# Attention scores and their maximum per node in one loop over the edges, with the split into 16-bit parts on GpSimd

## The chip, the cores and the metric

The kernel runs on one core of one Trainium2 chip. The metric is the device time of one execution in microseconds (us), as the median of several runs.

## The reference, cut to what matters

A graph network with four layers works on 3125 nodes of 256 features and 53,125 directed edges that are sorted by their target node. The change touches layer 1, graph attention with 8 heads of 32 features:

```
q, k, v = y @ Wq, y @ Wk, y @ Wv              # per node, 3125 x 256 each
e[edge, h]  = <q[dst, h], k[src, h]> * 32**-0.5
m[node, h]  = max over the node's edges of e  # and 0
p           = exp(e - m[dst])
out[node]   = sum p * v[src] / sum p          # per head
```

A later layer has a second graph of 32,768 edges (`by_dst3`), and layer 2 uses the first graph sorted by source (`by_src`). Both tables are built during the earlier layers, by scattering records into memory.

## The kernel before, in words

Edges are laid out in chunks of 128 edges (`EC`), each chunk belonging to one tile of 125 nodes; there are 440 chunks (`CH0`). Loops over the edges take four chunks a step (`BATCH`), so 110 steps, with four sets of buffers (`SLOTS`). The order on each engine is written out by hand. Every engine has its own program in a block, engines meet by semaphores, and a stage ends with a barrier over all engines. `done(st, b)` is the count that a semaphore has when step st - b is done; `with_ahead(st, n, ...)` does the work of step st + n inside step st. `edge_steps` makes a hardware loop with four steps in its body.

The stages in question follow each other:

- `edge_scores` (L703) makes the scores. GpSimd gathers, for each of the 128 edges of a chunk, one row of 512 numbers (key and value of the source node) from memory (`gather_rows`, L585: four gathers a step). VectorE makes a one-hot matrix per chunk (L601), TensorE turns it by a transpose in f32 (L694), ScalarE copies the turned one to SBUF (L752), TensorE multiplies it with the queries of the node tile, which spreads each node's query to its edges (L806). VectorE multiplies that with the gathered key (L779, 1024 columns a step) and sums over 32 columns (L783). SyncE writes the gathered value halves to memory in edge order (L734, `v_sorted`).
- `max0` sets the maxima to zero, a block of its own (L2742).
- `segment_max` (L817) makes the maxima. The scores of a step (128 edges x 32) are split into three bf16 parts by five small VectorE instructions (`split_steps`, L961 and L952), flipped by one TensorE transpose (L1017) and copied to SBUF by ScalarE (L882). ScalarE makes `away` = (lane - number of the edge's node)^2, so zero where node and edge belong together (L875). For each chunk TensorE adds, in PSUM, -1e30 times `away` (L1026, two banks of 512 columns) and the scores of each head spread over all 125 nodes (L1030, eight products with the matrices `select`). VectorE takes the maximum over the 128 edges for each of 8 heads (L972, 1024 columns a chunk) and merges it into the running maxima (L983, 8 columns). `ps` has two buffers of two banks, so a chunk's products wait for the reduction two chunks before. GpSimd builds `select` at the start (L903, L908) and then runs the stage's side program, which is `scatter` (L247): 166 scatters for `by_src` and 256 for `by_dst3`.
- `collect` loads the two scattered tables back into SBUF (L113, L119).
- `softmax_sum` (L1039) reads the sorted values, forms the exponentials and sums them per node. GpSimd has nothing to do in it.
- `turn_project` (out1), `network` (net1) and `gamma_norm` (ln1b) follow, with GpSimd idle in the network.

## Time and profile before

| | us |
|---|---|
| median of 3 runs | 7781.09 |
| lowest and highest run | 7780.2, 7792.99 |
| profiled execution, its own time | 7797.98 |
| profiled execution, its span | 7794.9 |
| TensorE busy | 5235.1 (67%) |
| VectorE busy | 4223.4 (54%) |
| GpSimd busy | 3334.1 (43%) |
| ScalarE busy | 1334.9 (17%) |

The span runs from the first instruction to the last. The shares are means over many stages that run one after the other, each with its own limit, so they do not tell what a change in one stage is worth. The stages of the change lie between 1693 us and 3377 us of the span.

### The profile page before, as it was taken

The numbers are of one execution on the slowest core, as the hardware profiler recorded it, in microseconds if no ns is written. First come the engines' busy times: TensorE is split into PE (matmuls) and PEld (weight loads), VectorE is DVE, ScalarE is ACT, GpSimd is POOL, SyncE is SP. The second block draws the span as 40 slices with busy tenths as digits, with TensorE's granted clock in tenths as the row PEclk, the third lists the DMA queues.
The fourth block names the chain that finished last, engine by engine and source line by source line (L and its number), as shares of the span: only waits on it lengthen the run. The fifth ranks groups of instructions, "written<-read, shape, count | busy, mean of one in ns | idle before, by whom it ended". The sixth has DMA issues, their size and how long they took to land. (4 is left out here: it accounts for less than half of the span.)

```text
span 7794.9 us, 103122 instructions
## 1 busy us (share of the span) xinstructions
PE 5235.1 (67%) x23864; PEld 3827.8 (49%) x23865; DVE 4223.4 (54%) x13812; ACT 1334.9 (17%) x4629; POOL 3334.1 (43%) x3531
## 2 busy tenths in 40 slices
PE   5775557966658779887798555693444336667965
PEld 3113335644545557755687334473333333446954
DVE  7895553066679989963211555315444332366632
ACT  0000002121113322222122100322001001232211
POOL 3717771037777730000112677004775772372013
PEclk6886777988889999967799777695555555676578
DMA  0003332349950003310354333101212111000035
GB/s 27 2 4 101 105 103 57 100 144 314 313 175 2 2 19 126 125 42 12 132 189 161 108 105 104 23 0 42 53 52 30 26 26 18 15 8 3 0 119 177
DMA packets 326954, 616.46 MB, mean 79 GB/s; under 512 B 93790, under 2 KB 211387, under 8 KB 316560
## 3 DMA queue, kind: packets, MB, share of 16 engines
q0 software_dynamic: 149360, 314.71, 15.5%
q1 hardware_dynamic: 177036, 299.40, 11.4%
q8 instruction: 61, 1.00, 0.1%
q14 instruction: 93, 0.76, 0.0%
q10 hardware_dynamic: 404, 0.59, 0.0%
HBM read 505.74 MB, written 108.70 MB: 79 GB/s over the span
## 5 line engine op out<-in xcount | busy, mean ns | idle before, releaser
L685 PE MATMUL sum_ps<-sum_rows,sum_oh 128*125 128x257 f32 (+1 forms) x1760 | 646.1, 531 | 514.9 <-DMA sum_rows<-z,sum_idx_s 240.0
L685 PEld LDWEIGHTS sum_ps<-sum_rows,sum_oh 128*125 128x125 f32 x1760 | 438.5, 261 | 721.7 <-issue 449.1
L972 DVE TENSOR_REDUCE max_top<-max_ps 125x8 f32<-125x1024 f32 (+1 forms) x720 | 726.2, 1009 | 42.4 <-PE max_ps L1030 32.3
L1026 PE MATMUL max_ps<-max_far,max_away 128*125 128x512 bf16 x1160 | 513.0, 442 | 242.3 <-DVE max_top L972 171.4
L585 POOL DMA_INDIRECT sum3a_rows<-z,sum3a_idx_s x440 | 416.9, 947 | 587.4 <-ACT sum3a_rec_s L571 454.2
L2170 POOL MEMSET disp_upto<- 125x125 f32 x3 | 0.6, 203 | 1426.3 <-ACTq L2167 1426.3
L247 POOL DMA_INDIRECT sorted_by_src<-graph_by_src_records,graph_by_src_row x416 | 430.5, 1035 | 386.0 <-POOLq L61 148.3
L1030 PEld LDWEIGHTS max_ps<-max_turned,max_select 128*125 128x125 bf16 x4640 | 485.7, 150 | 109.8 <-issue 30.0
L585 POOL DMA_INDIRECT scores_rows<-kv,scores_idx_s x440 | 417.7, 949 | 191.8 <-issue 124.6
L585 POOL DMA_INDIRECT sum3b_rows<-z2t,sum3b_idx_s x440 | 416.2, 946 | 189.7 <-issue 127.7
L1030 PE MATMUL max_ps<-max_turned,max_select 128*125 128x128 bf16 x4640 | 494.7, 234 | 0.0
L585 POOL DMA_INDIRECT sum_rows<-z,sum_idx_s x440 | 417.3, 948 | 156.0 <-issue 128.5
L585 POOL DMA_INDIRECT sum_rows<-y,sum_idx_s x440 | 418.0, 950 | 145.3 <-issue 126.1
L685 PE MATMUL sum3a_ps<-sum3a_rows,sum3a_oh 128*125 128x128 f32 x880 | 225.9, 437 | 342.8 <-DMA sum3a_rows<-z,sum3a_idx_s 314.7
L685 PE MATMUL sum3b_ps<-sum3b_rows,sum3b_oh 128*125 128x64 f32 x880 | 211.6, 421 | 353.6 <-DMA sum3b_rows<-z2t,sum3b_idx_s 311.9
L685 PEld LDWEIGHTS sum3a_ps<-sum3a_rows,sum3a_oh 128*125 128x125 f32 x880 | 195.0, 326 | 373.6 <-issue 326.2
L685 PEld LDWEIGHTS sum3b_ps<-sum3b_rows,sum3b_oh 128*125 128x125 f32 x880 | 193.0, 326 | 372.2 <-issue 175.9
L1229 PE MATMUL att_ps_a<-att_msg,att_oh 128*125 128x264 f32 (+1 forms) x1440 | 368.8, 401 | 4.1 <-DVE att_msg L1169 4.1
L1026 PEld LDWEIGHTS max_ps<-max_far,max_away 128*125 128x125 bf16 x1160 | 166.6, 144 | 334.5 <-DVE max_top L972 241.5
L665 DVE TENSOR_TENSOR l2g_acc<-l2g_acc,sum_ps 125x256 f32 x440 | 184.8, 420 | 229.7 <-PE sum_ps L685 182.0
L1229 PEld LDWEIGHTS att_ps_a<-att_msg,att_oh 128*125 128x125 f32 x1440 | 290.0, 249 | 33.7 <-issue 4.4
L665 DVE TENSOR_TENSOR l0g_acc<-l0g_acc,sum_ps 125x257 f32 x440 | 185.8, 422 | 217.9 <-PE sum_ps L685 170.3
(628 smaller groups left out, 11555.4 us busy)
## 6 DMA issues: line engine op xcount, KB each, us to landing
net1r_w<-in_L_ffn_W SPq DMA_DIRECT2D x64, 1024.0 KB
v_sorted<-scores_rows SPq DMA_DIRECT2D x110, 512.0 KB, 5.5
att_rows<-v_sorted SPq DMA_DIRECT2D x110, 512.0 KB
net_w<-in_L_ffn_W SPq DMA_DIRECT2D x60, 512.0 KB
net_w<-in_L_ffn_w SPq DMA_DIRECT2D x16, 1024.0 KB
out<-net1r_y SPq DMA_DIRECT2D x32, 256.0 KB, 6.4
out<-net_y SPq DMA_DIRECT2D x28, 256.0 KB, 4.0
sum_rows<-y,sum_idx_s POOLq DMA_INDIRECT x440
```

Of the source, the lines that this page charges most:

```text
L247: pool.indirect_dma_start(table.sorted_d, bass.IndirectOffsetOnAxis(ap=table.row[:, n:n + 1], axis=0), table.records[:, n * FIELDS:(n + 1) ...
L585: pool.indirect_dma_start(rows[st.slot][:].rearrange("p (u f) -> p u f", u=BATCH)[:, u, 0:width], None, table, bass.IndirectOffsetOnAxis(a ...
L665: nc.vector.tensor_tensor(to, to, ps[st.slot % 2][:, u * 512:u * 512 + wide], ALU.add).then_inc(added if last else adds, 1)
L685: ins = nc.tensor.matmul(ps[st.slot % 2][:, u * 512:u * 512 + wide], oh[st.slot][:, u * 128:u * 128 + P], rows[st.slot][:, u * wide:(u + 1 ...
L972: nc.vector.tensor_reduce(top[st.slot % 2][:, u * heads:(u + 1) * heads], ps[u % 2][:].rearrange("p (h e) -> p h e", e=EC), AX.X, ALU.max) ...
L1026: nc.tensor.matmul(ps[u % 2][:, bank * 512:(bank + 1) * 512], away[st.slot][:, u * 128:u * 128 + P], far[:], start=True, stop=False, skip_ ...
L1030: ins = nc.tensor.matmul(ps[u % 2][:, h * EC:(h + 1) * EC], select[:, at:at + P], turned[st.slot % 2][:], start=False, stop=h % 4 == 3, sk ...
L1229: nc.tensor.matmul(ps_a[:, u * 512:u * 512 + wide], oh[st.slot][:, u * 128:u * 128 + P], msg[st.slot][:, u * wide:(u + 1) * wide], start=T ...
L2170: nc.gpsimd.memset(upto[:], 1.0).then_inc(made, 1)
```

## The change

`edge_scores` and `segment_max` of layer 1 give way to one function, `score_max`, with one loop of 110 steps over the edges. (`segment_max` stays for a later layer.) `max0` stands before it.

- The one-hot matrices of VectorE and the f32 transposes go. `away`, which the maximum needs anyway, is transposed in bf16 (`swing`) and ScalarE makes the turned one-hot from it as relu(1 - away) (`unveil`).
- TensorE works on the maxima of step st and on the transposes and queries of step st + 3. The queries are made in two halves of two chunks, and so is VectorE's product with the keys (512 columns each). VectorE's sum stays one instruction of 1024 columns and writes to a small buffer, from which ScalarE copies to `scores`.
- The split into three bf16 parts is done by GpSimd in four instructions (`cut`), once a step, ahead of the four gathers of the step four later.
- The scatters leave the loop: 166 + 210 of them run beside `softmax_sum`, the other 46 beside `network`. `collect` moves behind the network.

```
+        ps = [s.ps(f"ps{u}", [P, heads * EC]) for u in range(2)]
+        ps_q = [s.ps(f"ps_q{h}", [EC, 2 * D]) for h in range(2)]
+        ps_t, ps_p = s.ps("ps_t", [P, 1024], BF16), s.ps("ps_p", [128, 1024], BF16)
...
+                def cut(st):
...
+                    pool.wait_ge(scored, done(st))
+                    pool.sem_inc(go, 1)
+                    pool.wait_ge(flipped, done(st, 2))
+                    pool.sem_inc(go, 1)
+                    nc.gpsimd.tensor_copy(part[0], val).then_inc(splits, 1)
+                    pool.wait_ge(splits, 3 * st.k + 1)
+                    pool.sem_inc(go, 1)
+                    pool.wait_ge(split, done(st, 1))
+                    pool.sem_inc(go, 1)
+                    nc.gpsimd.tensor_tensor(left, val, part[0], ALU.subtract).then_inc(splits, 1)
+                    pool.wait_ge(splits, 3 * st.k + 2)
+                    pool.sem_inc(go, 1)
+                    nc.gpsimd.tensor_copy(part[1], left).then_inc(splits, 1)
+                    pool.wait_ge(splits, 3 * st.k + 3)
+                    pool.sem_inc(go, 1)
+                    nc.gpsimd.tensor_tensor(part[2], left, part[1], ALU.subtract).then_inc(split, 1)
+
+                def gather(st):
+                    pool.wait_ge(staged, 2 * st.k + 2)
+                    pool.sem_inc(go, 1)
+                    pool.wait_ge(multiplied[1], done(st, SLOTS))
+                    pool.sem_inc(go, 1)
+                    pool.wait_ge(saved[st.slot], 16 * (st.turn + 1))
+                    pool.sem_inc(go, 1)
+                    for u in range(BATCH):
+                        pool.indirect_dma_start(rows[st.slot][:].rearrange("p (u f) -> p u f", u=BATCH)[:, u, :], None, kv_table,
...
+                for k in range(SLOTS):
+                    gather(Step(0, k))
+                nc.gpsimd.memset(select[:], 0.0).then_inc(selects, 1)
...
+                with pool.Fori(1, loops) as i:
+                    for r in range(SLOTS):
+                        cut(Step(i - 1, r))
+                        gather(Step(i, r))
...
+            @block.scalar
...
+                def body(st):
+                    with_ahead(st, 3, steps, make)
+                    with_ahead(st, 3, steps, unveil)
+                    with_ahead(st, 1, steps, keep)
+                    store(st)
+                    with_ahead(st, 6, steps, stage)
...
+            @block.vector
...
+                def total(st):
+                    dve.wait_ge(multiplied[0], done(st))
+                    dve.wait_ge(multiplied[1], done(st))
+                    dve.wait_ge(stored, done(st, SLOTS))
+                    dve.wait_ge(split, done(st, SLOTS))
...
+                def body(st):
+                    tiles = tiles_of(nc, dve, mybir.EngineType.DVE, blk, st)
+                    reduce(st, 0)
+                    with_ahead(st, 2, steps, lambda x: multiply(x, 1))
+                    reduce(st, 1)
+                    merge(st, 0, tiles[0])
+                    with_ahead(st, 2, steps, total)
+                    reduce(st, 2)
+                    merge(st, 1, tiles[1])
+                    reduce(st, 3)
+                    merge(st, 2, tiles[2])
+                    with_ahead(st, 3, steps, lambda x: multiply(x, 0))
+                    merge(st, 3, tiles[3])
...
+            @block.tensor
...
+                def highest(st, u):
+                    if u == 0:
+                        pe.wait_ge(kept, done(st))
+                        pe.wait_ge(aways, done(st))
+                    pe.wait_ge(reduced[(u + 2) % BATCH], done(st, 1 if u < 2 else 0))
...
+                def body(st):
+                    third = st.ahead(3, steps)
+                    highest(st, 0)
+                    if third is not None:
+                        swing(third)
+                        tiles = tiles_of(nc, pe, mybir.EngineType.PE, blk, third)
+                    highest(st, 1)
+                    highest(st, 2)
+                    if third is not None:
+                        queries(third, 0, tiles)
+                    with_ahead(st, 1, steps, flip)
+                    highest(st, 3)
+                    if third is not None:
+                        queries(third, 1, tiles)
...
-                    edge_scores(nc, c, "scores", kv_d, q, rec_d, blk_d, CH0, heads, hd ** -0.5, scores, v_sorted)
                     vector_steps(nc, "max0", lambda step, V: step(V.memset(best[:], 0.0)))
-                    segment_max(nc, c, "max1", scores, heads, heads, rec_d, blk_d, CH0, best, None, None,
-                                [(by_src, SRC_AT[4], C0 - SRC_AT[4]), (by_dst3, 0, C3)])
-                    collect(nc, "collect", [by_src, by_dst3])
-                    softmax_sum(nc, c, "att1", heads, hd, rec_d, blk_d, CH0, attended, best, heads, v_sorted, scores, None, False)
+                    score_max(nc, c, "scores", kv_d, q, rec_d, blk_d, CH0, heads, hd ** -0.5, scores, v_sorted, best)
+                    softmax_sum(nc, c, "att1", heads, hd, rec_d, blk_d, CH0, attended, best, heads, v_sorted, scores, None, False,
+                                [(by_src, SRC_AT[4], C0 - SRC_AT[4]), (by_dst3, 0, DST3_AT)])
...
-                            I["L1_gnn_ffn_b2"], c["ones"], y)
+                            I["L1_gnn_ffn_b2"], c["ones"], y, side=[(by_dst3, DST3_AT, C3 - DST3_AT)])
+                collect(nc, "collect", [by_src, by_dst3])
```

`swing` is four bf16 transposes, `queries(st, h)` two products of 256 columns in f32, `flip` one bf16 transpose. `make`, `stage`, `keep` and `reduce` do what they did in `segment_max`. `DST3_AT` is 210, `SRC_AT[4]` is 250, `C0` 416 and `C3` 256.

## Rows read from the trace of the kernel before

**Rows 1.** Busy time by stretch (scores, maxima, projection): us, busy and count, clock, DMA.

```profile
1690.00:2262.00 572.00, 355.20 (x1320) 274.74 (x1320) 378.72 (x660) 89.25 (x330) 417.66 (x440) 0.82 0.94 303
2284.00:2895.00 611.00, 486.33 (x4499) 359.59 (x4497) 594.24 (x1415) 185.11 (x749) 402.45 (x420) 1.00 0.02 2
...
3378.00:3470.00 92.00, 89.72 (x221) 55.73 (x222) 42.42 (x147) 20.42 (x62) 0.00 (x0) 0.50 0.02 6
```

**Rows 2.** Groups by line in 2284 to 2895 us (maxima): busy, mean | idle before.

```profile
L972 DVE TENSOR_REDUCE max_top<-max_ps 125x8 f32<-125x1024 f32 x440 | 534.6, 1215 | 11.0 <-issue 9.1 <-PE max_ps L1030 1.7
L247 POOL DMA_INDIRECT sorted_by_dst<-model_by_dst_records,model_by_dst_row x256 | 245.9, 961 | 79.8 <-issue 79.8
```

**Rows 3.** Timeline of VectorE in the maxima: start, duration, instruction.

```profile
2511.28 1.22 DVE L972 TENSOR_REDUCE max_top<-max_ps 125x8 f32<-125x1024 f32 x1 [0.40 <-issue]
...
2888.00 1.22 DVE L972 TENSOR_REDUCE max_top<-max_ps 125x8 f32<-125x1024 f32 x1
...
2889.13 0.15 DVE L983 TENSOR_TENSOR l1e_best<-l1e_best,max_top 125x8 f32 x1
2889.21 1.23 DVE L972 TENSOR_REDUCE max_top<-max_ps 125x8 f32<-125x1024 f32 x1
```

**Rows 4.** Groups by line in 1690 to 2262 us (scores).

```profile
L585 POOL DMA_INDIRECT scores_rows<-kv,scores_idx_s x440 | 417.7, 949 | 191.8 <-issue 124.6 <-ACT scores_rec_s L571 62.6 <-DMA v_sorted<-scores_rows 4.3
...
L779 DVE SCALAR_TENSOR_TENSOR scores_prod<-scores_ps_q,scores_rows 128x1024 f32<-128x1024 f32 x110 | 134.3, 1221 | 172.1 <-DMA scores_rows<-kv,scores_idx_s 79.4 <-issue 59.6 <-PE scores_ps_q L806 33.0
```

**Rows 5.** Timeline of one step in the scores.

```profile
2000.64 1.99 PE L806 MATMUL scores_ps_q<-l1g_attended,scores_oht 125*128 x8 [0.21 <-issue]
...
2000.89 1.22 DVE L783 TENSOR_REDUCE l1e_scores<-scores_prod 128x1024 f32 x1 [0.16 <-DVE scores_prod L779]
...
2002.03 1.10 DVE L601 TENSOR_SCALAR scores_oh<-model_iota,scores_rec_s 128x125 f32<-128x125 f32 x4
```

**Rows 6.** Timeline of TensorE in the maxima, two banks apart.

```profile
2288.80 0.38 PE L1026 MATMUL max_ps<-max_far,max_away 128*125 128x512 bf16 x1
...
2289.70 0.38 PE L1026 MATMUL max_ps<-max_far,max_away 128*125 128x512 bf16 x1
```

**Rows 7.** Groups by line in 6700 to 7110 us (maxima of a later layer).

```profile
L972 DVE TENSOR_REDUCE max_top<-max_ps 125x4 f32<-125x512 f32 x280 | 191.6, 685 | 31.4 <-PE max_ps L1030 30.6
```

**Rows 8.** Timeline of GpSimd in a later network: a copy, then a gather.

```profile
3909.78 0.18 POOL L2338 COPY net1r_idx<-model_slots 128x2 int32 x1 [11.04 <-PE net1r_ps_t L2374]
3910.74 0.97 POOL L2342 DMA_INDIRECT net1r_rows<-y,net1r_idx  x1 [0.79 <-POOL net1r_idx L2338]
```

**Rows 9.** Timeline of the start of the maxima, max0 included.

```profile
2263.73 0.23 DVE L2742 MEMSET l1e_best<- 125x200 f32 x1 [1.89 <-PEq L61]
2264.82 3.51 POOL L903 MEMSET max_select<- 128x4096 bf16 x1 [18.57 <-POOLq L61]
...
2268.49 11.80 POOL L908 TENSOR_SCALAR_AFFINE_SELECT max_select<-max_select 128x4096 bf16<-128x4096 bf16 x3 [0.15 <-POOL max_select L903]
...
2272.73 3.62 DVE L961 CAST max_parts<-max_val_s 128x32 bf16<-128x32 f32 x1
...
2280.46 1.02 POOL L247 DMA_INDIRECT sorted_by_src<-graph_by_src_records,graph_by_src_row  x1 [0.16 <-issue]
...
2280.90 0.18 DVE L961 CAST max_parts<-max_val_s 128x32 bf16<-128x32 f32 x1
...
2283.73 1.23 DVE L972 TENSOR_REDUCE max_top<-max_ps 125x8 f32<-125x1024 f32 x1 [0.54 <-PE max_ps L1030]
```

**Rows 10.** Timeline: first instruction of the scores, stage edges around the softmax.

```profile
1693.44 0.20 ACT L570 CAST scores_idx_s<-graph_by_dst_rec 128x4 int32<-128x4 f32 x1 [5.29 <-DVEq L766]
...
2891.93 1.09 DVE L983 TENSOR_TENSOR l1e_best<-l1e_best,max_top 125x8 f32 x4 [0.21 <-DVE l1e_best L983]
...
2901.38 0.52 ACT L571 COPY att_rec_s<-graph_by_dst_rec 128x16 f32<-128x16 f32 x4 [15.80 <-DVEq L1120]
...
3376.19 0.43 DVE L1189 TENSOR_TENSOR l1g_attended<-l1g_attended,att_ps_a 125x264 f32 x1 [0.21 <-DVE l1g_attended L1189]
```

More of the change, by code:

```diff
@@ L1047, in softmax_sum @@
+def softmax_sum(nc, c, name, heads, hd, rec, blk, chunks, acc, per_node, pn, sorted_rows, scores, stored, leaky, side=()):
     vw = heads * hd
@@ L1073, in weights @@
             return msg[st.slot][:].rearrange("p (u f) -> p u f", u=BATCH)[:, :, vw:wide]
+        program = scatters(nc, s, side)
         with s.block() as block:
@@ L1106, in _ @@
                 edge_steps(act, steps, body)
+            if side:
+                @block.gpsimd
+                def _(pool):
+                    program(pool)
             if sorted_rows is not None:
@@ L2612 @@
 SRC_AT = (55, 85, 225, 235, 250)
+DST3_AT = 210
 def model(nc, I, out, probes=None):
```

282 lines of the change are left out of this document (189 added, 93 removed).

## The prediction

> **What bounds the kernel now.** I read the busy time by stretch first. In the scores (the first line of [rows 1]) the DMA engines are busy 0.94 of the time at 303 GB/s, TensorE 62% and VectorE 66%: the stretch goes at the pace of the gathers, 440 of them in some 570 us. In the maxima (the second line of [rows 1]) VectorE is busy 594.2 of 611 us and DMA 0.02: it goes at VectorE's pace. The two stages lean on different resources, and that is what a merged loop can use. From the first instruction of the scores to the first of the softmax [rows 10] is 2901.38 - 1693.44 = 1207.9 us, `max0` and `collect` included. Next I read the groups by line. In the maxima the reduction of 1024 columns takes 1215 ns, 440 times, with 11 us of idle time before it [rows 2]; nothing feeds it late. In the scores GpSimd's gather takes 949 ns [rows 4], and VectorE idles 172 us before its product [rows 4]. Last I read timelines, for the pace of an instruction behind another, which is shorter than its record: a reduction starts 1.21 us after the one before with a merge between them [rows 3], and the sum over 1024 columns gives way to the next instruction after 1.14 us [rows 5].
>
> **Part 1: VectorE's step in the merged loop.** It loses the one-hots and the five split instructions. What stays: four reductions with their merges, 4 x 1.21 = 4.84 [rows 3]; one sum of 1024 columns, 1.14 [rows 5]; two products of 512 columns in place of one of 1024. The only 512-column work of VectorE that I have is a reduction, recorded at 685 ns [rows 7]; records overlap the next by 0.08 (1.22 against a pace of 1.14), so 0.605 each, 1.21. Sum 7.19. The jump of the hardware loop shows as 0.40 of issue once in four steps [rows 3], so 0.10 more: 7.3 us a step. The waits that are new to VectorE (for `scored`, `stored`, `split`) are all on things a step or more old. They would cost something only where GpSimd falls behind, which is the next part.
>
> **Part 2: GpSimd's step.** Four gathers at 0.949 [rows 4] with 0.31 between them (79.8/256, [rows 2]): 3.80 + 0.93 = 4.73. Then `cut`, on the path of the next flip and queued ahead of the next gathers. GpSimd has no operation of this kind in the trace before. The nearest row is a copy of 128x2 at 0.18 [rows 8], and VectorE's 128x32 cast is 0.18 too [rows 9]; four instructions at 0.18 are 0.72. Each but the first waits for the result of the one before. Such a link is bounded below by 0.15, memset to select [rows 9], and above by 0.79, copy to gather [rows 8], where a `sem_inc` stands between as it does here. But 0.31 of that 0.79 stands ahead of any gather. I take 0.45 for the link that holds two waits and 0.30 for the other two, 1.05 in all; 0.79 from the last instruction to the first gather, as in the row it is nearest to; and 0.31 from a gather to the first instruction. Sum of `cut`: 0.72 + 1.05 + 0.79 + 0.31 = 2.87, and the step 7.6 us. With all links at 0.15 and gathers following at 0.31 it is 4.73 + 0.72 + 0.45 + 0.62 = 6.5; with the three links at 0.79 it is 4.73 + 0.72 + 2.37 + 0.79 + 0.31 = 8.9. So GpSimd's range straddles VectorE's 7.3, and the value that I take lies just above it.
>
> **Part 3: TensorE's, ScalarE's and the DMA's step.** TensorE: eight banks at 0.45 (two in 0.90, [rows 6]) are 3.6, the queries of four chunks 2.0 [rows 5], five bf16 transposes about 0.3 (a bank moves 1024 columns in 0.45, so 0.056 for 128). Sum 5.9, against 7.3 to 7.6: 80% busy, the share it has in the maxima (486/611), where the granted clock is 1.00 [rows 1]. In its order the products of the next chunk can start as soon as the reduction two before is done, and then have about 1 us in hand before VectorE asks for them. ScalarE: the maxima load it with 185 us in 110 steps, 1.7 a step [rows 1]; an activation of 512 columns and one small copy are added, still under 3. DMA: the same bytes spread over 7.6 us a step and not some 5.2; no longer a limit. These three cost nothing as long as the clock holds; without that, see the last rival.
>
> **Part 4: the start and the end of the loop.** `max0` adds 1.1 (memset to next block, 2264.82 - 2263.73) to 3.0 with its edge of 1.89 [rows 9]; I take 1.5. The first gather comes 1.4 later. GpSimd issues all 16 first gathers before it makes `select`: 16 x 1.25 = 20.0, then 15.6 for `select` (2280.46 - 2264.82, [rows 9]), and only then the first `cut`. That one and the way over flip, copy and first products to the first reduction take about 5 (3.3 from the end of `select` before, [rows 9], and 2 for `cut`). Start: 43.5 us. In the last three steps VectorE has no products or sums, 4.9 each.
>
> The Trainium skill ("SBUF — State Buffer", on the ports that VectorE and GpSimd share) says that a VectorE cast can be shut out by a GpSimd instruction, while a tensor_reduce never contends and a tensor_tensor with both inputs in SBUF only contends with GpSimd's reads. The trace agrees with its first half: the cast took 3.62 us beside `select` and 0.18 after it [rows 9]. By its second half the new loop is safe but for the four merges, under 0.16 us each [rows 3].
>
> **Sum.** Start 43.5, 107 steps x 7.6 = 813.2, three steps 14.7, edge to the softmax 2.0: 873.4. Against 1207.9 that saves 334.5. What is given back:
> - The softmax had an idle GpSimd and lasted from 2901.38 to 3376.62, 475.2 us [rows 10]. Now 166 + 210 = 376 scatters run beside it, at 0.961 + 0.31 = 1.27 [rows 2]: 477.5, and about 2 for the last to land. So it becomes 5 us longer. If each scatter were slowed by 0.1 beside VectorE's other instructions, 38 more.
> - `collect` cost 2901.38 - 2893.02 = 8.4 with its edges [rows 10], 6.4 beyond the 2.0 counted above; it is paid at its new place. The 46 scatters beside the network are 58 us, hidden as the network is longer; if they were bare they'd cost these 58.
>
> Net 334.5 - 5 - 6.4 = 323. Profiled execution: 7797.98 - 323 = 7475 (span 7472). The median of the runs shown is 16.9 below the profiled execution, so I forecast 7458 us.
>
> **The rivals.**
> - *VectorE sets the pace.* The links in `cut` are short (GpSimd under 7.3). For it: the link of 0.15 [rows 9]. Against: the one of 0.79 [rows 8]. 107 x 0.3 = 32 less: 7426. If the start is shorter too, about 7410.
> - *A dear cut.* All three links at 0.79: 8.9 us a step, 107 x 1.3 = 139 more, 7597. For it: the only row in which a `sem_inc` stands between two GpSimd instructions [rows 8]. The same can come from the instructions: each at twice its 0.18 makes the step 8.3, 107 x 0.72 = 77 more, 7535. The Trainium skill ("GPSIMD Engine Reference", Performance versus the Vector engine) speaks for this, as it has elementwise work on GpSimd about twice as slow as on VectorE; at 32 columns no row here shows it, and the 128x2 copy's 0.18 is no evidence against.
> - *TensorE's clock falls.* TensorE, at 5.9 us of work a step at full clock, loses its slack below a clock of 5.9/7.6 = 0.78. In the scores the clock was 0.82 with the engine busy 62%, and in the projection it was 0.50 throughout, though TensorE was busy 89.7 of 92 us [rows 1]: once slow, a chain can stay slow. At a clock of 0.65 the step is 9.1: 7618. At 0.50, the lower of its two levels, it is 11.8 us, 107 x 4.2 = 449 more: 7907, slower than before. The point from which the kernel is slower is a gain used up, (7781 - 7458)/107 = 3.0 more, so a step of 10.6 us, a clock of 0.56. Against it: the maxima ran at 1.00 with gaps of the same kind, and the merged loop puts more work into them.
> - *The loop doesn't overlap.* Waits in a ring (`scored` to `cut` to flip to products to reduction to the next sum) make each step a sum. Counted through, `cut` of step st works on scores two steps old, so I give this little.
>
> **How the numbers follow.** GpSimd sets the pace near 7.6: 0.42. VectorE sets it: 0.30. A dear cut: 0.17. Clock partly lost: 0.05. Clock at the lower level: 0.04. Ring of waits or a stretched softmax: 0.02. All but the lower-level clock are faster by over 0.2%, which is about what a measurement of this kernel can tell from no change: faster 0.95, same 0.01, slower 0.04. The range goes from the short start with VectorE's pace, 7405, to just above the dear cut, 7610. The likeliest case alone spans 7.4 to 8.0 us a step, 7437 to 7501.
>
> **What would show it.** In the profile after: GpSimd's four small instructions between the gathers with the time from the last gather of a step to the first of the next (2.87 + its 0.949 record apart); starts of a step's first reduction 7.6 us apart, or 7.3 with VectorE without gaps; idle time of TensorE at `flip` or `kept` in the first case, and none of VectorE in the second; a clock near 1.00 in the loop; the first reduction some 43 us after the start; the softmax at 475 to 485 us. I am wrong if GpSimd's small instructions take 0.5 us or more, if the clock is under 0.8, or if the softmax grows by more than 30 us.

## The result, and the profile after

The kernel after takes 7479.72 us (median of 4 runs, 7466.4 to 7495.89), the kernel before beside it 7780.65 (4 runs, 7780.13 to 7792.99). The ratio is 0.961, with a 95% interval of 0.9584 to 0.9637: about 301 us faster. I had forecast 7458 with a range of 7405 to 7610, so the time lies in the range and the saving is 93% of the 323 us that I had worked out. The likeliest case, that GpSimd sets the loop's pace, is not what happened: VectorE does. The profiled execution of after took 7495.89 us (span 7493.4, clock 0.753), that of before 7797.98 (7794.9, 0.753).

First the page of after, part 1, busy time and share of the span. VectorE lost 190 us of work and GpSimd gained 118: 100 of it are the 440 small instructions of `cut`, most of the rest are the scatters, which became longer:

```profile
PE 5078.4 (68%) x23864; PEld 3722.8 (50%) x23865; DVE 4033.3 (54%) x12932; ACT 1338.8 (18%) x4519; POOL 3452.5 (46%) x3971
```

Then the busy time by stretch of after, columns as in [rows 1]: the merged loop in the first line, the softmax in the second.

```profile
1735.00:2549.00 814.00, 673.54 (x5781) 519.75 (x5779) 791.50 (x1201) 274.34 (x958) 501.84 (x859) 1.00 0.67 205
2551.00:3053.00 502.00, 416.81 (x2200) 333.01 (x2200) 444.42 (x1431) 103.43 (x331) 376.28 (x376) 0.91 0.38 117
```

The two stretches of [rows 1] had VectorE at 66% and at 97%, the DMA at 0.94 and at 0.02. Merged, VectorE is busy 97% of 814 us, the DMA 0.67, TensorE 83%, and the clock is 1.00, its higher level. The bytes are the same; on TensorE the 440 transposes are now in bf16. The gain has two parts. From the first staged record to the softmax VectorE was busy 990 of 1207 us before (1694 to 2901 us) and is busy 799 of 857 us after (1694 to 2551 us). So some 191 us are VectorE's work that went away (the one-hots and the split), and some 159 us are its idle time that the overlap removed. What the overlap would give with the one-hots still on VectorE was not run.

The groups by line of VectorE in the loop, the answer to [rows 2, 4]:

```profile
L1129 DVE TENSOR_REDUCE scores_top<-scores_ps 125x8 f32<-125x1024 f32 x440 | 534.3, 1216 | 43.1 <-PE scores_ps L1203 22.0 <-DVE l1e_best L1139 14.8 <-issue 1.1
L1113 DVE SCALAR_TENSOR_TENSOR scores_prod<-scores_ps_q,scores_rows 128x512 f32<-128x512 f32 x215 | 146.2, 680 | 0.0
L1122 DVE TENSOR_REDUCE scores_val_s<-scores_prod 128x32 f32<-128x1024 f32 x108 | 130.7, 1210 | 0.0
```

Of the 43.1 us of idle time before the reductions, 22.0 are put down to TensorE, and 20.99 of these are the one wait at the start of the loop; 14.8 are the ends of the hardware loop. In between VectorE hardly waits for anybody. The groups of GpSimd in the same stretch show waits for VectorE:

```profile
L1017 POOL DMA_INDIRECT scores_rows<-kv,scores_idx_s x423 | 403.3, 953 | 190.8 <-issue 187.6 <-DVE scores_prod L1113 1.7 <-DVE scores_val_s L1122 1.5
L996 POOL CAST scores_parts<-scores_val_s 128x32 bf16<-128x32 f32 x109 | 23.4, 215 | 40.1 <-DVE scores_val_s L1122 39.9
L1001 POOL TENSOR_TENSOR scores_rest<-scores_val_s,scores_parts 128x32 f32<-128x32 f32 x109 | 26.6, 244 | 31.9 <-POOL scores_parts L996 31.9
```

The first instruction of `cut` idles 39.9 us for VectorE's sum. An engine that waits for the other now and then is the one with time to spare. The timeline of GpSimd, with the end of one step, a `cut`, and the start of the next `cut`:

```profile
2000.46 0.95 POOL L1017 DMA_INDIRECT scores_rows<-kv,scores_idx_s  x1 [0.30 <-issue]
2001.41 0.22 POOL L996 CAST scores_parts<-scores_val_s 128x32 bf16<-128x32 f32 x1
2001.91 0.24 POOL L1001 TENSOR_TENSOR scores_rest<-scores_val_s,scores_parts 128x32 f32<-128x32 f32 x1 [0.28 <-POOL scores_parts L996]
2002.32 0.21 POOL L1004 CAST scores_parts<-scores_rest 128x32 bf16<-128x32 f32 x1 [0.17 <-POOL scores_rest L1001]
2002.71 0.24 POOL L1007 TENSOR_TENSOR scores_parts<-scores_rest,scores_parts 128x32 bf16<-128x32 f32 x1 [0.18 <-POOL scores_parts L1004]
2003.77 0.97 POOL L1017 DMA_INDIRECT scores_rows<-kv,scores_idx_s  x1 [0.82 <-issue]
...
2009.18 0.21 POOL L996 CAST scores_parts<-scores_val_s 128x32 bf16<-128x32 f32 x1 [0.68 <-DVE scores_val_s L1122]
```

From the end of one gather at 2001.41 to the start of the next at 2003.77 `cut` takes 2.36 us. A step of GpSimd alone would be 4 gathers and 3 gaps, 4.73, and these 2.36: 7.09. Four steps of the 110 are longer, 8.7 to 8.9 us, each with a gap of some 2 us before one gather that the profile puts down to issue; the cause is open.

The timeline of VectorE in the loop, one step and the start of the step four later; the loop's jump stands before the first line and before the last:

```profile
1767.01 1.22 DVE L1129 TENSOR_REDUCE scores_top<-scores_ps 125x8 f32<-125x1024 f32 x1 [0.56 <-DVE l1e_best L1139]
1768.15 0.68 DVE L1113 SCALAR_TENSOR_TENSOR scores_prod<-scores_ps_q,scores_rows 128x512 f32<-128x512 f32 x1
1768.75 1.21 DVE L1129 TENSOR_REDUCE scores_top<-scores_ps 125x8 f32<-125x1024 f32 x1
...
1773.49 0.68 DVE L1113 SCALAR_TENSOR_TENSOR scores_prod<-scores_ps_q,scores_rows 128x512 f32<-128x512 f32 x1
1774.10 0.15 DVE L1139 TENSOR_TENSOR l1e_best<-l1e_best,scores_top 125x8 f32 x1
1774.33 1.23 DVE L1129 TENSOR_REDUCE scores_top<-scores_ps 125x8 f32<-125x1024 f32 x1
...
1796.77 1.23 DVE L1129 TENSOR_REDUCE scores_top<-scores_ps 125x8 f32<-125x1024 f32 x1 [0.52 <-DVE l1e_best L1139]
```

Four steps take 1796.77 - 1767.01 = 29.76 us, 7.44 each; the first of them alone 7.32. Over the first 107 steps the mean is 7.44 too.

Now the edges. The timeline of all engines at the start of the loop (the first staged record, first gather, `select`, first `cut`, first reduction), to set beside [rows 9] and the first line of [rows 10]:

```profile
1693.96 0.20 ACT L570 CAST scores_idx_s<-graph_by_dst_rec 128x4 int32<-128x4 f32 x1 [7.07 <-DVEq L1100]
...
1695.26 0.94 POOL L1017 DMA_INDIRECT scores_rows<-kv,scores_idx_s  x1 [59.70 <-ACT scores_rec_s L571]
...
1714.96 3.52 POOL L1024 MEMSET scores_select<- 128x4096 bf16 x1
1718.63 11.80 POOL L1028 TENSOR_SCALAR_AFFINE_SELECT scores_select<-scores_select 128x4096 bf16<-128x4096 bf16 x3
1730.39 0.21 POOL L996 CAST scores_parts<-scores_val_s 128x32 bf16<-128x32 f32 x1
...
1734.87 1.23 DVE L1129 TENSOR_REDUCE scores_top<-scores_ps 125x8 f32<-125x1024 f32 x1 [20.99 <-PE scores_ps L1203]
```

The softmax of after, the scatters by line (2551 to 3053 us), and in a second fence the timeline of its end, where [rows 10] had VectorE's last add as the last event:

```profile
L247 POOL DMA_INDIRECT sorted_by_dst<-model_by_dst_records,model_by_dst_row x210 | 209.5, 998 | 67.3 <-issue 67.3
L247 POOL DMA_INDIRECT sorted_by_src<-graph_by_src_records,graph_by_src_row x166 | 166.7, 1004 | 64.8 <-issue 50.0 <-POOLq L61 14.5 <-DMA sorted_by_src<-graph_by_src_records,graph_by_src_row 0.3
```

```profile
3044.60 0.96 POOL L247 DMA_INDIRECT sorted_by_dst<-model_by_dst_records,model_by_dst_row  x1 [0.30 <-issue]
3053.17 0.80 SPq L1758 DMA_DIRECT2D out_w<-in_L_gnn_Wo_w  x2
3053.22 0.36 DVE L2953 TENSOR_SCALAR l1p_inv<-l1g_attended 125x200 f32<-125x200 f32 x1 [26.73 <-PEq L61]
```

VectorE has nothing to do for 26.73 us before the next stage's first instruction. The stage now ends with GpSimd's scatters.

A table by stage, from the first record of each in the timelines of the two profiled executions (us):

| | before | after |
|---|---|---|
| first staged record to first instruction of the softmax | 1207.9 | 857.3 |
| softmax | 476.3 | 502.0 |
| out1 | 108.7 | 108.2 |
| network and collect | 159.3 | 167.8 |

That is -350.6 + 25.7 - 0.5 + 8.5 = -317; the spans differ by 301.5. `max0` is inside the first row before and ahead of it after, where it takes some 2 us. The other 15 us are spread over untouched stages. The largest part, 7 us, lies late in the kernel, between the first instruction on `sum3b` and the first on `root`; this same code took 1483 to 1515 us in the profiled executions of eight of the kernels here. The 15 us are of the size by which runs of one kernel differ (the 4 of after by 29.5 us), and I draw nothing from them.

### The profile page after: what moved, and what is told of

Same layout as the page of the kernel before. It is cut to its first block and busy times, and to the rows that moved or that the text cites. A ratio compares the mean times of both kernels' runs of the same rounds, so it can differ in the third digit from the quotient of the medians.

```text
span 7493.4 us, 102368 instructions
## 1 busy us (share of the span) xinstructions
PE 5078.4 (68%) x23864; PEld 3722.8 (50%) x23865; DVE 4033.3 (54%) x12932; ACT 1338.8 (18%) x4519; POOL 3452.5 (46%) x3971
## 5 line engine op out<-in xcount | busy, mean ns | idle before, releaser
L1129 DVE TENSOR_REDUCE scores_top<-scores_ps 125x8 f32<-125x1024 f32 x440 | 534.3, 1216 | 43.1 <-PE scores_ps L1203 22.0
L1199 PE MATMUL scores_ps<-scores_far,scores_away 128*125 128x512 bf16 x880 | 349.0, 397 | 140.0 <-DVE scores_top L1129 138.2
L1203 PEld LDWEIGHTS scores_ps<-scores_turned,scores_select 128*125 128x125 bf16 x3520 | 337.1, 139 | 70.9 <-issue 1.9
L1203 PE MATMUL scores_ps<-scores_turned,scores_select 128*125 128x128 bf16 x3520 | 349.4, 222 | 0.0
L247 POOL DMA_INDIRECT sorted_by_dst<-model_by_dst_records,model_by_dst_row x256 | 253.6, 991 | 197.8 <-issue 197.8
L812 POOL DMA_INDIRECT max_rows<-gat,max_idx_s x280 | 264.2, 944 | 91.0 <-issue 78.4
```

Of the source, the lines that this page charges most:

```text
L247: pool.indirect_dma_start(table.sorted_d, bass.IndirectOffsetOnAxis(ap=table.row[:, n:n + 1], axis=0), table.records[:, n * FIELDS:(n + 1) ...
L812: pool.indirect_dma_start(rows[st.slot][:, u * stride:(u + 1) * stride], None, table, bass.IndirectOffsetOnAxis(ap=idx_s[st.slot][:, u:u + ...
L1129: V.tensor_reduce(top[st.slot % 2][:, u * heads:(u + 1) * heads], ps[u % 2][:].rearrange("p (h e) -> p h e", e=EC), AX.X, ALU.max).then_in ...
L1199: nc.tensor.matmul(ps[u % 2][:, bank * 512:(bank + 1) * 512], away[st.slot][:, u * 128:u * 128 + P], far[:], start=True, stop=False, skip_ ...
L1203: ins = nc.tensor.matmul(ps[u % 2][:, h * EC:(h + 1) * EC], select[:, at:at + P], turned[st.slot % 2][:], start=False, stop=h % 4 == 3, sk ...
```

## The experiments

All are edits of the kernel after unless said otherwise. The median of a set is compared with that of before on the same chip, by ratio. The stage times are from each profiled execution.

**apart: the loops separate, the scatters where after has them.** It tells what the merge is worth without the moving of the scatters, and what the moving costs.

```
+                    edge_scores(nc, c, "scores", kv_d, q, rec_d, blk_d, CH0, heads, hd ** -0.5, scores, v_sorted)
                     vector_steps(nc, "max0", lambda step, V: step(V.memset(best[:], 0.0)))
-                    score_max(nc, c, "scores", kv_d, q, rec_d, blk_d, CH0, heads, hd ** -0.5, scores, v_sorted, best)
+                    segment_max(nc, c, "max1", scores, heads, heads, rec_d, blk_d, CH0, best, None, None)
```

> The two loops stay apart as in the kernel before; only the scatters and collect are moved (376 scatters beside the softmax, 46 beside the network). If the scatters' new place cost what the changed kernel's trace shows, the loop of the maxima keeps its 630 us from 2263 us to its last merge, the softmax grows from 476 to about 502 us and collect is paid at its new place at no net cost: total 22 to 30 us over the kernel before, about 7807. The rival: the longer softmax comes from something that the merged loop left behind (its clock, its data in flight); then the softmax stays at 476 to 481 us here and the total at 7780 to 7790. In both cases the merging alone is worth the rest, some 325 us.

Measured: 7819.32 us (7807.53 to 7842.77, 10 runs), ratio 1.0043 (1.0031 to 1.0056). From the first record to the softmax 1199.9, the softmax 503.1, network and collect 167.5. So the moving of the scatters costs some 33 us by itself (0.0043 of 7787.59; 24 to 44 by the interval, 27 by the stage times), a little more than the 22 to 30 expected. The softmax is as long as in after without any merged loop before it, so the rival is out. The merge alone is worth 1199.9 - 857.3 = 343 us. The separate maxima took as long without scatters beside them as with: 608.9 and 609.1 us from their first reduction to their last merge.

**cut_on_vector: the split made by VectorE in the merged loop.** The same four instructions, each put between VectorE's reductions where its operand is ready.

```
-                    nc.gpsimd.tensor_copy(part[0], val).then_inc(splits, 1)
...
+                    def first():
+                        dve.wait_ge(scored, done(st))
+                        dve.wait_ge(flipped, done(st, 2))
+                        V.tensor_copy(part[0], val).then_inc(splits, 1)
...
```

> The merged loop with the split's four small instructions on VectorE, spread between its reductions, and nothing but gathers on GpSimd. If VectorE sets the pace (7.43 us a step measured), each of the four adds its pace of about 0.09 to 0.12 and the step becomes 7.8 to 7.9: 40 to 50 us more than the changed kernel, about 7520 to 7530. If GpSimd's 7.07 a step were what matters, or a ring of waits through the split, the time stays within 10 us or falls, to 7470 or less.

Measured: 7597.94 us (7585.07 to 7604.04, 4 runs), ratio 0.9754 (0.9729 to 0.9779); the loop 928.4 us, 113.6 more than after. The timeline of VectorE at the end of a step:

```profile
2007.65 0.68 DVE L1086 SCALAR_TENSOR_TENSOR scores_prod<-scores_ps_q,scores_rows 128x512 f32<-128x512 f32 x1
2008.25 0.16 DVE L1116 CAST scores_parts<-scores_rest 128x32 bf16<-128x32 f32 x1
2008.33 0.15 DVE L1137 TENSOR_TENSOR l1e_best<-l1e_best,scores_top 125x8 f32 x1
2008.44 0.19 DVE L1120 TENSOR_TENSOR scores_parts<-scores_rest,scores_parts 128x32 bf16<-128x32 f32 x1
2009.48 1.23 DVE L1127 TENSOR_REDUCE scores_top<-scores_ps 125x8 f32<-125x1024 f32 x1 [0.85 <-issue]
```

The four instructions are 0.16 to 0.25 us each, some 0.7 a step. But between the last of them and the next reduction stand 0.85 us in which VectorE waits for nothing that the profile shows; over 1900 to 2300 us these are 31.8 us in 47 steps, 0.68 each. I read it so: where three small instructions follow one another, nothing long is left to cover what the engine issues ahead of the next step. That is argued and not shown, as no run puts the four at other places; a better order might win part of it back. Over the whole loop such idle time comes to 70.3 us here, and to 15.9 in after, the jumps included. The difference is about half of the 113.6. Another 50 are VectorE's busy time (841.8 us against 791.5), and 12 are waits for TensorE (34.2 us against 22.0), whose granted clock was 0.93 in this loop and 1.00 in after. So on VectorE the split costs 1.06 us a step (113.6/107), and in after, on GpSimd, the loop doesn't wait for it. I had expected 40 to 50 us: the busy time was right, the issue and the waits I had at nothing. From the first record to the softmax this run takes 969.3 us. So the merge, with the split left on VectorE, saves 1199.9 - 969.3 = 231 us, of 343 with it on GpSimd.

**extra1 and extra4: more work in GpSimd's cut.** Copies of `cut`'s own instructions into spare tiles, one or all four, ahead of the real ones. They tell who sets the pace, and what one set costs.

```
+                    for n, op in enumerate(extra):
+                        pool.wait_ge(spared, 4 * st.k + n + 1)
+                        pool.sem_inc(go, 1)
+                        op().then_inc(spared, 1)
```

> One more 128x32 copy on GpSimd at the head of each split (result not used). GpSimd's step goes from 7.07 to about 7.5 (0.21 and a link of 0.17 to 0.28), VectorE's is 7.43. VectorE sets the pace: 0 to 8 us more than the changed kernel, loop of 815 to 823 us. If GpSimd had set the pace, all of 0.4 to 0.5 x 107 = 43 to 53 us would be added.

> All four of the split's instructions done twice on GpSimd (the first set's result is not used), so its step goes from 7.07 to 8.8 to 9.0. GpSimd then sets the pace: the loop grows by 107 x (8.9 - 7.43) = 157 us (145 to 170), total about 7635. This is the case that the forecast feared, a dear split. If there were a further reserve (waits of the split overlapped by something), under 100 us.

Measured, extra1: 7470.68 us (7466.4 to 7486.5), ratio 0.9595 (0.957 to 0.962), the loop 815.4 us against 814.8. A copy more in every step costs nothing. GpSimd's idle time for VectorE's sum falls from 39.9 to 19.4 us. The copy was cheaper than I had expected, though, as it needs no link to the next instruction: where GpSimd doesn't wait, its step goes from 7.09 to 7.24. If GpSimd set the pace, it would have cost 107 x 0.15 = 16 us, and not 43 to 53; the loop grew by 0.6.

Measured, extra4: 7603.9 us (7597.09 to 7609.93), ratio 0.9762 (0.9738 to 0.9785), the loop 936.1 us. Now GpSimd does set the pace. Its timeline, the first instruction of three steps:

```profile
2102.42 0.22 POOL L1000 CAST scores_spare<-scores_val_s 128x32 bf16<-128x32 f32 x1
...
2110.98 0.22 POOL L1000 CAST scores_spare<-scores_val_s 128x32 bf16<-128x32 f32 x1
...
2119.60 0.22 POOL L1000 CAST scores_spare<-scores_val_s 128x32 bf16<-128x32 f32 x1
```

No idle time in brackets, 8.56 and 8.62 us a step. VectorE's group in 1900 to 2300 us shows the other side, now with real waits for TensorE, which waits for the parts:

```profile
L1144 DVE TENSOR_REDUCE scores_top<-scores_ps 125x8 f32<-125x1024 f32 x186 | 226.4, 1218 | 61.0 <-PE scores_ps L1218 54.9 <-DVE l1e_best L1154 3.6 <-issue 0.5
```

GpSimd's step went from 7.1 or 7.2 to 8.6, so a set of four costs 1.4 us. I had expected 1.7 to 1.9, and the loop to grow by 145 to 170 us; it grew by 121.

**narrow: VectorE's sum over half the columns.** It leaves out half of the scores (they stay zero); VectorE's step gets shorter, GpSimd's stays.

```
-                    V.tensor_reduce(val_s[st.slot][:], prod[st.slot % 2][:].rearrange("p (h d) -> p h d", h=BATCH * heads),
+                    V.tensor_reduce(val_s[st.slot][:, 0:half], prod[st.slot % 2][:, 0:2 * D].rearrange("p (h d) -> p h d", h=half),
```

> VectorE's sum takes only 512 of the 1024 columns of a step, so half of the scores is left out. VectorE's step falls by 0.53 to 6.90, GpSimd's stays at 7.07. If VectorE sets the pace down to GpSimd's and not below, the loop loses 107 x 0.36 = 38 us (815 to 777) and GpSimd then waits for VectorE in hardly any step; if GpSimd is no bound at all it loses 57; if TensorE (5.9 of work) or a ring of waits sets the pace it loses under 20.

Measured: 7442.59 us (7435.8 to 7447.94), ratio 0.9542 (0.9522 to 0.9562), the loop 787.5 us, 27 less. GpSimd's timeline:

```profile
2102.60 0.22 POOL L996 CAST scores_parts<-scores_val_s 128x32 bf16<-128x32 f32 x1
...
2109.69 0.22 POOL L996 CAST scores_parts<-scores_val_s 128x32 bf16<-128x32 f32 x1
...
2116.93 0.22 POOL L996 CAST scores_parts<-scores_val_s 128x32 bf16<-128x32 f32 x1
...
2124.02 0.22 POOL L996 CAST scores_parts<-scores_val_s 128x32 bf16<-128x32 f32 x1
```

Steps of 7.09, 7.24 and 7.09, with no idle time before the cut; every fourth is 7.24 or so, four in the loop are 8.7 to 9.0, and the mean from the fifth to the 107th is 7.19. That is GpSimd's own pace, read where VectorE doesn't hold it, and it lies 0.25 us under VectorE's 7.44. VectorE had become faster by the 0.53 us between its sums (1210 and 680 ns), but only these 0.25 could be had, 27 us of 57. I had expected 38, with 7.07 for GpSimd's step.

**other_onehots: the softmax's one-hots by another instruction.** In after the scatters beside the softmax take 1.00 us where they took 0.961 beside the maxima [rows 2]. The suspect was VectorE's tensor_scalar.

```
-                    ins = one_hot(nc, c, oh, rec_s, st, u)
+                    ins = nc.vector.scalar_tensor_tensor(oh[st.slot][:, u * 128:u * 128 + P], c["iota"][:, 0:P],
+                                                         rec_s[st.slot][:, u * FIELDS + 1:u * FIELDS + 2], c["ones"][:, 0:P],
+                                                         ALU.is_equal, ALU.mult)
```

> In both softmax stages VectorE makes the one-hots with scalar_tensor_tensor (both inputs in SBUF) in place of tensor_scalar. In the changed kernel a scatter beside the softmax takes 1.00 us and 0.96 once VectorE is done. If it is the tensor_scalar that holds a port GpSimd needs for its descriptors, the 376 scatters go back to 0.96 and the softmax stage from 502 to 486 us, if its own VectorE work does not become longer; that instruction may take longer itself and bound the stage, at 0.1 us x 440 = 44 us. If the slowing comes from the other VectorE instructions or the loads, scatters stay at 1.00 or rise.

Measured: 7480.49 us (7478.51 to 7508.94), ratio 0.9592 (0.9573 to 0.9612), the softmax 505.6 us. The scatters did not get faster (1.005 and 1.016 us). A miss, and not a clean one: the instruction that I put in has two inputs in SBUF, which may be as much in the way.

**no_second_input: the message product of the softmax without its second input.** It leaves out the weighting of the messages. Between the two stood a closer reading: in after, from 2600 to 2800 us, the scatters that start within VectorE's product of value and weight take 1.04 us on average (76 of 151), those that start within the add from PSUM 0.957 (19). The add is a tensor_tensor as well, with one input in SBUF.

```
-                        weights(st)[:, u, :].unsqueeze(2).broadcast_to([EC, heads, hd]), ALU.mult).then_inc(msgs[u], 1)
+                        nc.vector.tensor_reduce(msg[st.slot][:, u * wide:u * wide + vw], vals.unsqueeze(2), AX.X,
+                                                ALU.add).then_inc(msgs[u], 1)
```

> The kernel after, with the message product of the softmax stage (value times weight, two inputs in SBUF, 440 times 0.42 us) replaced by a reduction over one element of the same 256 values, which reads one input and leaves the weighting out. In after a scatter of GpSimd takes 1.04 us where it starts 0.20 us into such a product (76 of 151 scatters between 2600 and 2800 us start in one), 0.99 on average beside the one-hots, and 0.957 where it starts beside the add from PSUM or beside nothing. Theory A: the product's second SBUF input holds up the scatter's descriptors. Then the scatters come down to 0.96 to 0.98 on average and the softmax stage, which is as long as its 376 scatters and their end, goes from 502 to 490 to 495; the rest of the kernel stays. Theory B: the stretch comes from something else that runs at the same time (DMA traffic, the semaphores, VectorE's writes). Then the scatters stay at 1.00 and the stage at 501 to 503.

Measured: the softmax 486.4 us against 502.0 (the loop 815.3); in all 7473.64 us (7459.26 to 7489.29, 4 runs), ratio 0.9588 (0.957 to 0.9606). The groups of GpSimd in 2551 to 3053 us, and after them those of VectorE in the same stretch:

```profile
L247 POOL DMA_INDIRECT sorted_by_dst<-model_by_dst_records,model_by_dst_row x210 | 202.1, 962 | 66.1 <-issue 66.1
```

```profile
L1376 DVE TENSOR_REDUCE att_msg<-att_rows 128x256 f32<-128x256 f32 x440 | 180.5, 411 | 6.7 <-ACT att_msg L1289 6.7
```

VectorE's instruction takes as long as the product did (411 and 416 ns), the bytes are the same, and the scatters are back at 962 ns. That is theory A, and somewhat more than I had expected from it: 15.6 us of the stage. Those that start in the new instruction take 0.958 us; those that start in a one-hot still take 0.976 (87 of them). The Trainium skill ("SBUF — State Buffer", Who interferes with whom) says that a VectorE instruction with two SBUF inputs contends with a GpSimd instruction that reads SBUF. The trace agrees, and shows it for an indirect DMA's instruction too. But where that page has the loser blocked until the other ends, the scatters lose 0.08 us on average beside a product of 0.42; and where it infers that a tensor_tensor leaves GpSimd's writing of DMA descriptors alone, this scatter is held up.

**dst180: 180 instead of 210 scatters of `by_dst3` beside the softmax.** The other 30 go beside the network, which has room.

```
-DST3_AT = 210
+DST3_AT = 180
```

> Only 180 of the second table's scatters beside the softmax, 76 beside the network. 346 x 1.31 = 453 plus 8 for the last landing is under VectorE's 475, and 76 x 1.26 = 96 is under the network's 159. So the softmax stage falls from 502 to 476 to 478, the network stays at 161: 24 to 26 us less than the changed kernel, about 7454. If the softmax were slowed by the scatters on VectorE itself, less: 5 to 15.

Measured: 7451.15 us (7443.58 to 7479.15, 5 runs), ratio 0.9566 (0.9544 to 0.9589); the softmax 478.2 us, which is VectorE's pace again, network and collect 167.3, so the 30 are hidden there. The softmax came out as expected.

**both: dst180, and `select` built before the loop.** GpSimd builds it at the end of the combine stage, behind its last gather.

```
-                nc.gpsimd.memset(select[:], 0.0).then_inc(selects, 1)
...
+                if select is not None:
+                    build(pool)
```

> 180 scatters beside the softmax, and GpSimd builds the select matrices after the last gather of the stage before, where it is idle for some 60 us, and not between its first gathers and the first split. The first reduction comes 15.6 us earlier (27 us after the start of the stage, not 43), and the loop keeps its 815. Total 40 us under the changed kernel: about 7440. The rival: the first steps then wait for the key rows and for GpSimd's gathers, as VectorE starts with no gather in hand, and 5 to 10 of the 15.6 us come back in the loop, 7445 to 7450.

Measured: 7443.14 us (7440.59 to 7472.22, 5 runs), ratio 0.9553 (0.9531 to 0.9575). The intervals don't separate it from dst180. The start of the loop is 25.5 us, 15.4 less, but the scores begin 9 us later than in dst180 (1707.8 and 1698.6); the combine stage before them takes 13 us more (129.7 and 116.8 from its first instruction to the first staged record). The timeline of VectorE in the combine stage shows why:

```profile
1637.59 2.54 DVE L1980 TENSOR_SCALAR comb_mask<-comb_val 125x256 int32<-125x256 f32 x1
1640.05 0.27 DVE L1981 TENSOR_SCALAR comb_low<-comb_val 125x256 int32<-125x256 f32 x1
1640.24 4.06 DVE L1982 TENSOR_TENSOR comb_nan<-comb_val 125x256 int32<-125x256 f32 x1
1644.22 3.93 DVE L1973 TENSOR_SCALAR comb_val<-comb_rows,model_pw 125x256 f32<-125x256 f32 x1
...
1648.54 3.94 DVE L1990 COPY_PREDICATED comb_val<-comb_low,comb_fill 125x256 f32<-125x256 int32 x1
...
1654.38 0.42 DVE L1982 TENSOR_TENSOR comb_nan<-comb_val 125x256 int32<-125x256 f32 x1
1654.71 0.35 DVE L1973 TENSOR_SCALAR comb_val<-comb_rows,model_pw 125x256 f32<-125x256 f32 x1
```

and that of GpSimd beside it:

```profile
1636.45 3.52 POOL L933 MEMSET l1e_select<- 128x4096 bf16 x1
1640.12 12.06 POOL L937 TENSOR_SCALAR_AFFINE_SELECT l1e_select<-l1e_select 128x4096 bf16<-128x4096 bf16 x3
```

The mask, usually 0.29 us, is over at 1640.1, just after the memset; the next two that are shut out take 4.06 and 3.93 us, as long as one of the three selects (12.06/3). With a fourth, 3.94 us, four instructions lose 13 us, in a stage that VectorE paces. These are the 13 us by which the stage is longer.

**select_in_net0 and dst180_again.** The same `select`, built behind the last gather of the first routed network, where VectorE mostly idles; and dst180 again, on the same chip in the same rounds.

```
+            select = picker.sb("select", [128, BATCH * heads * 128], BF16)
             routed(nc, c, "net0", y_d, slots[:, 0:32], None, 1024, ACT.Relu, I["L0_ffn_w1"], I["L0_ffn_b1"], I["L0_ffn_w2"],
-                   I["L0_ffn_b2"], 4, 8, out_d)
+                   I["L0_ffn_b2"], 4, 8, out_d, select=select)
```

> As both (180 scatters beside the softmax, the select matrices built ahead of the loop), but GpSimd builds them at the end of the first routed network, behind its last gather, where VectorE is idle most of the time and its work there is copies and adds out of PSUM. If what both lost at the end of the combine stage was VectorE's instructions shut out by the four GpSimd instructions (2.54, 4.06, 3.93 and 3.94 us where 0.29, 0.42, 0.35 and 0.45 are usual, 13 us together, with nothing to hide them), then here the same stretching falls into VectorE's idle time: the start stays at 25.4 us, the end of the combine stage goes back to its old length, and the time is 13 to 15 us under dst180: 7437 where dst180 is 7451. If the earlier scores start in both had another cause (the longer program of the combine stage, the clock), or if VectorE's copies of the network are as much in the way here, it stays within 8 us of dst180.

> The kernel of dst180 once more, for a comparison on the same chip in the same rounds as select_in_net0: 7445 to 7455 us, softmax stage 478, ratio 0.956 to 0.957.

Measured: 7438.97 us (7432.15 to 7449.21, 5 runs), ratio 0.9546 (0.9532 to 0.956), and 7459.06 us (7452.46 to 7472.35, 5 runs), ratio 0.9577 (0.9562 to 0.9591). The five runs of each don't overlap; the medians are 20 us apart, where 13 to 15 were expected. dst180_again lies 4 us above its own forecast; its interval overlaps that of dst180. The timeline of VectorE in select_in_net0, beside GpSimd's select from 1482.86 to 1494.7:

```profile
1487.46 1.23 DVE L2643 TENSOR_TENSOR net_y<-net_ps_y,net_b 128x1024 f32<-128x1024 f32 x1 [13.58 <-PE net_ps_y L2613]
```

That one VectorE instruction in the 12 us takes as long as without the select (1.23 us, and 1.22 in dst180_again). One of its inputs comes from PSUM; that this is what spares it, one instruction doesn't show. The scores begin at 1695.1 (1696.5 in dst180_again), and the start of the loop is 24.7 us instead of 41.0. That is 1.4 and 16.3 us, 18 of the 20; the rest is open. It has the lowest median of all versions that leave nothing out: 4.5% under before, and by the ratios 0.7% under after, which ran on another chip.

## Why the prediction was right, and where it was not

**The gain as a whole: right.** That the two stages lean on different resources, and so can lie beside each other, is what the stretches of after show. The forecast of the merged part was 873.4 us, the profile has 857.3.

**VectorE's step: right but for 0.14 us.** I had 7.19 and 0.10 for the jump; the trace has 7.32 and 0.46/4 = 0.115. The products begin 0.60 us ahead of the next instruction, as estimated from the 685-ns reduction. What I missed is the last merge of a step: it stands behind the product and ahead of the next step's first reduction, and from its start 0.23 us pass to that reduction (1774.10 to 1774.33), and not 0.08. Why is open.

**GpSimd's step: wrong, the term `cut` was too large.** I took 2.87 us, it takes 2.36. Two parts of it failed. A gather's record is followed by the first instruction without a gap, where I had 0.31. And the links are 0.28, 0.17 and 0.18, where I had 0.45, 0.30 and 0.30: the nearest row was the memset to select, 0.15 [rows 9], and not the copy to gather of 0.79 [rows 8]. That last number holds only for what it showed, from an instruction to an indirect DMA (0.82). The instructions themselves are 0.21 and 0.24 us, dearer than my 0.18, and too little to matter. By this GpSimd's step is 7.09, 7.19 on average, and not 7.6, and the pacemaker is VectorE; extra1 shows it (nothing for a copy more), narrow from the other side (0.25 us of 0.53 to be had), and extra4 shows GpSimd as the pacemaker once it is made slow enough. The rival that I gave 0.30 is the one that happened. In time the error was small, 7.6 against 7.44, because the two paces were close. That was luck: the likeliest case had the wrong engine in the lead.

**The dear cut: did not come.** The Trainium skill ("GPSIMD Engine Reference", Performance versus the Vector engine) has GpSimd about twice as slow on elementwise work. Its figure is for 2048 columns, and at 32 the trace doesn't bear it out: GpSimd took 0.21 and 0.24 us where VectorE took 0.17 and 0.18 to 0.20 for the same four in cut_on_vector: 1.2 to 1.35 times.

**The clock: held**, 1.00 in the loop at 83% busy, as in the maxima of before (1.00 at 80%).

**Start: right, end: 4 us short.** 40.9 us to the first reduction after the first staged record, where I had 43.5 with 1.5 of it for `max0`, which now lies ahead of that record. The last three steps took 18.6 us (2531.23 to 2549.88), where I had 14.7: the sum and the second half of the product run two steps ahead, so the first of the three still has both (7.26 us). 1.3 us from the last merge (2549.9) to the softmax, where I had 2.0.

**The softmax: wrong, +25.7 instead of +5.** I had seen that the 376 scatters would be as long as the stage, and took 1.27 each from beside the maxima. Beside the softmax they were 1.00 + 0.31, 16 us more in all. My own sentence on a slowdown beside VectorE's other instructions priced the case, at 0.1 each, but I left it out of the sum. And the end after the last scatter is 7.6 us (3045.56 to 3053.17), not 2. That makes 22 us against the 21 that were missing, and 502 is outside the 475 to 485 us that I had named. The cause of the slower scatters is VectorE's product with two inputs in SBUF, shown by no_second_input: with one input in its place the mean is back at 0.962. I had asked of the loop which of VectorE's instructions have two inputs in SBUF, and not of the softmax. The one-hots slow the scatters a little too (0.99 for those that start in one, in after), and that part I didn't separate. With 30 scatters fewer there (dst180) 24 of the 25.7 us come back.

**Collect: right**, 6.8 us at its new place where I had 6.4 beyond its edge, and the scatters beside the network stayed hidden, 46 as well as 76.

**The sum.** Merged part 16 us better than forecast, softmax 21 worse, network and collect 2 worse: 7 us of the 21 by which forecast and profile differ (7475 and 7496). The rest is in stages that the change does not touch. That the first two nearly cancel is luck; they have nothing to do with each other.

## What to carry to other kernels

Two stages whose long poles are different engines are worth merging (here VectorE and the gathers), and the merged pace was the largest of the engines' sums, each counted with the gaps of its own instructions; for a short chained instruction the gap cost about as much as the work (0.17 to 0.28 us beside 0.21 to 0.24), so take it from a row with the same pair of kinds. Count also what the change takes off the busiest engine: more than half of the gain here was that. When background work is moved beside another stage, check that it still ends before its host does, with the duration that it has beside that host's instructions, and shift a few of its pieces if not. A long GpSimd instruction belongs where VectorE idles, as in select_in_net0.

## What the hardware showed that I had not expected

- GpSimd's scatter is held up by a VectorE instruction with two SBUF inputs: 1.04 us for those starting within such a product and 0.957 within an add from PSUM, 0.962 on average over all once the product read one input.
- Small instructions on VectorE can cost as much in idle issue as in work: 0.68 us a step ahead of the next step's reduction in cut_on_vector, beside four instructions that are 0.7 us by themselves. The cause is argued above, not shown.
- From one small GpSimd instruction to the next that needs its result pass 0.17 to 0.28 us, from there to an indirect DMA 0.82, and from an indirect DMA to a small instruction nothing. In the merged loop the indirect DMAs show a gap of some 2 us once in 26 steps.
- Beside a 128x4096 select on GpSimd (3.9 us) VectorE instructions of 0.35 to 0.45 us with all operands in SBUF took 3.9 to 4.1 (not all of them: one kept its 0.43), beside the memset ahead of it (3.5 us) one of 0.29 took 2.5. The one add with a PSUM input that ran beside a select kept its 1.23 us.
